# First expert's products among the gates and turnings of an eight-expert layer

**Profiler page.** One profiled execution on the slowest core, in us unless ns is written; L12 is line 12 of the kernel. 1 busy time (PEld: TensorE's weight loads), 2 busy tenths in 40 slices (PEclk: granted clock), 3 DMA queues, 4 the chain that ended last, 5 costly groups with the idle time before them and its releaser, 6 DMA issues. The chain is left out here.

```text
span 2338.6 us, 30387 instructions
## 1 busy us (share of the span) xinstructions
PE 2269.0 (97%) x10960; PEld 1832.4 (78%) x10960; DVE 1180.3 (50%) x2058; ACT 989.8 (42%) x2598; POOL 860.1 (37%) x710
## 2 busy tenths in 40 slices
PE   7999999999999999999999998999999999998999
PEld 5888888888888886777977675667888888886887
DVE  6332323142323348996144445676666666667222
ACT  5534344344444346555366555554443344433000
POOL 3332222313133226774033321434544445443341
PEclk9999999999999999999999999999999999999999
DMA  4121111102021112221011102121101111101110
GB/s 156 33 63 37 41 46 32 54 24 65 17 68 32 32 55 68 73 58 41 14 28 28 28 1 72 59 63 37 46 27 35 30 46 46 28 14 50 41 54 36
DMA packets 56269, 104.05 MB, mean 44 GB/s; under 512 B 7617, under 2 KB 9153, under 8 KB 56001
## 3 DMA queue, kind: packets, MB, share of 16 engines
q1 hardware_dynamic: 51088, 91.20, 13.1%
q0 software_dynamic: 5040, 11.01, 1.7%
HBM read 100.09 MB, written 2.10 MB: 44 GB/s over the span
## 5 line engine op out<-in xcount | busy, mean ns | idle before, releaser
L71 PE MATMUL ps<-all_xn_hi,l_wq_hi 128*128 128x512 f32 x608 | 248.8, 409 | 3.0 <-POOL l_wq_lo L1590 2.8
L71 PE MATMUL ps<-l_wo_hi,l_heads_hi 128*128 128x512 f32 x608 | 248.5, 409 | 1.6 <-DVE l_heads_lo L2252 1.1
L75 PE MATMUL ps<-all_xn_lo,l_wq_hi 128*128 128x512 f32 x608 | 241.1, 396 | 0.0
L74 PE MATMUL ps<-all_xn_hi,l_wq_lo 128*128 128x512 f32 x608 | 240.4, 395 | 0.0
L74 PE MATMUL ps<-l_wo_hi,l_heads_lo 128*128 128x512 f32 x608 | 238.0, 391 | 0.0
L75 PE MATMUL ps<-l_wo_lo,l_heads_hi 128*128 128x512 f32 x608 | 237.7, 391 | 0.0
L825 POOL TENSOR_TENSOR all_h<-all_h,l_recip 128x512 f32<-128x512 f32 x64 | 66.6, 1041 | 323.6 <-DVE l_recip L1097 320.9
L1763 ACT ACTIVATE all_h<-all_h,l_neg_max 128x128 f32<-128x128 f32 x256 | 99.8, 392 | 178.5 <-DVE l_neg_max L1846 178.5
L1087 DVE TENSOR_TENSOR all_h<-ps,l_bias 128x512 f32<-128x512 f32 x64 | 44.2, 690 | 239.2 <-PE ps L894 172.3
L1604 POOL TENSOR_TENSOR l_q<-l_straight,l_crossed 128x512 f32<-128x512 f32 x64 | 83.2, 1300 | 159.4 <-DVE l_crossed L1801 158.6
L71 PEld LDWEIGHTS ps<-all_xn_hi,l_wq_hi 128*128 128x128 f32 x608 | 114.6, 188 | 31.9 <-POOL l_wq_lo L1590 6.2
(11 more groups left out here) (292 smaller groups left out, 5694.2 us busy)
## 6 DMA issues: line engine op xcount, KB each, us to landing
l_stage<-in_l_wq SPq DMA_DIRECT2D x76, 256.0 KB, 2.6
l_stage<-in_l_wo SPq DMA_DIRECT2D x76, 256.0 KB, 2.6
l_stage<-in_l_wv SPq DMA_DIRECT2D x43, 256.0 KB, 2.7
l_stage<-in_l_wk SPq DMA_DIRECT2D x43, 256.0 KB, 2.7
moe_stage<-in_experts SPq DMA_DIRECT2D x32, 256.0 KB, 2.7
glu_w<-in_glu_w POOLq DMA_DIRECT2D x28, 256.0 KB, 3.0
glu_scales<-in_glu_scale SPq DMA_DIRECT2D x7, 512.0 KB, 3.7
glu_stage<-in_glu_w POOLq DMA_DIRECT2D x7, 512.0 KB, 4.1
```

What stands on the lines that cost most here:

```text
L71: ins = nc.tensor.matmul(out, wh, xh, start=first, stop=False)
L74: nc.tensor.matmul(out, wl, xh, start=False, stop=False)
L75: return nc.tensor.matmul(out, wh, xl, start=False, stop=last)
```

**Old kernel.**

| what | value |
|---|---|
| median of three runs | 2340.89 us (2340.64 to 2343.32) |
| the profiled execution | 2340.33 us, span 2338.6 us, granted clock 0.994 |
| TensorE matmul busy | 2269.0 us, 97% of the span |
| VectorE busy | 1180.3 us, 50% |
| ScalarE busy | 989.8 us, 42% |
| GpSimd busy | 860.1 us, 37% |
| the layer of experts | from about 2136 us to the end |

**Task.**

```python
def _L3_ffn_ref(x, gate_w, expert_w):
    TOP_K = 2
    E = gate_w.shape[-1]                       # 8
    logits = jnp.einsum('bsh,he->bse', x, gate_w)
    topv, topi = jax.lax.top_k(logits, TOP_K)
    w = jax.nn.softmax(topv, axis=-1)
    onehot = jax.nn.one_hot(topi, E, dtype=x.dtype)
    w_e = jnp.einsum('bske,bsk->bse', onehot, w)
    out = jnp.einsum('bsh,eho,bse->bso', x, expert_w, w_e)
    return out
...
x = x + _L3_ffn_ref(_layernorm(x, axis=-1), L3_ffn_gate_w, L3_ffn_expert_w)
```

**Modification.** On TensorE, twelve products for each of tiles 0, 1 and 2 of the first expert follow the gates of the first half, tile 3 follows the turning of the second half, and tile 4 follows the gates of the second half; then the logits are turned, and the rest follows. These early products wait for no count of `added`. The logits move to banks 4 and 5. The loop over pairs of experts on TensorE becomes straight code. GpSimd gives itself the first count of `w_free`, so that it splits the first expert's weights when they have landed. On VectorE, the low part of the second half of `xn` (`vector_low`) is made after the copy of the first half's logits.

```diff
--- before.py
+++ after.py
@@ -204,6 +204,9 @@
             v.wait_ge(self.before.turned, odd - HB + 1)
             nc.vector.tensor_scalar(G.h[:, odd % HB, :], G.x[:, odd, :], G.mean_var[:, odd, 0:1],
                                     G.rstd[:, odd:odd + 1], ALU.subtract, ALU.mult).then_inc(self.odd_made, 1)
+
+    def vector_low(self, v):
+        nc, G = self.nc, self.G
         for tile in range(HB, B):
             cols = slice(tile * P, (tile + 1) * P)
             v.wait_ge(self.hi_done, tile - HB + 1)
@@ -491,7 +494,7 @@
     E = d["experts"].shape[0]
     E2 = 2
     NP = E2 * C
-    STAGES = 4
+    STAGES, LOGITS = 4, HB
     with ExitStack() as ctx:
         t = Tiles(nc, ctx, "moe", G.stretch)
         stage = t.sb("stage", [P, STAGES, D])
@@ -534,6 +537,7 @@
         @block.gpsimd
         def _(pool):
             pool.sem_inc(stage_free, STAGES)
+            pool.sem_inc(w_free, 1)
             pool.wait_ge(small_in, 32)
             nc.gpsimd.tensor_copy(gate[0][:], gate_raw[:]).then_inc(gate_split, 1)
             pool.wait_ge(gate_split, 1)
@@ -557,33 +561,44 @@
 
         @block.tensor
         def _(pe):
-            pe.sem_inc(w_free, 1)
+            def gates(hf):
+                for c in range(C):
+                    last = product(nc, G.ps[0:E, LOGITS + hf, :], at(gate, ALL, c),
+                                   at(G.xn, ALL, c, slice(hf * HALF, (hf + 1) * HALF)), c == 0, c == C - 1)
+                last.then_inc(logits_done, 1)
+
+            def expert(e, tile):
+                if tile == 0:
+                    pe.wait_ge(w_ready, (e + 1) * C)
+                if e or tile > HB:
+                    pe.wait_ge(added, e * B + tile + 1)
+                for c in range(C):
+                    last = product(nc, G.ps[:, tile, :], at(G.xn, ALL, c, slice(tile * P, (tile + 1) * P)),
+                                   at(w, ALL, e % E2, slice(c * D, (c + 1) * D)), c == 0, c == C - 1,
+                                   w_free if tile == 0 and c == 0 else None)
+                last.then_inc(projected, 1)
+
             pe.wait_ge(gate_split, 2)
             pe.wait_ge(norm.before.lo_done, HB)
-
-            for hf in range(2):
-                if hf == 1:
-                    norm.tensor(pe)
-                    pe.wait_ge(norm.lo_done, HB)
-                for c in range(C):
-                    last = product(nc, G.ps[0:E, hf, :], at(gate, ALL, c),
-                                   at(G.xn, ALL, c, slice(hf * HALF, (hf + 1) * HALF)), c == 0, c == C - 1)
-                last.then_inc(logits_done, 1)
+            gates(0)
+            for tile in range(HB - 1):
+                expert(0, tile)
+            pe.wait_ge(logits_out, 1)
+            norm.tensor(pe)
+            expert(0, HB - 1)
+            pe.wait_ge(norm.lo_done, HB)
+            gates(1)
+            expert(0, HB)
             pe.wait_ge(logits_out, 2)
             for tile in range(B):
                 last = nc.tensor.transpose(G.ps[:, B - 1, tile * E:(tile + 1) * E],
                                            logits_turned[:, tile * P:(tile + 1) * P], G.ident[0:E, 0:E])
             last.then_inc(logits_done, 1)
-            with pe.Fori(0, E // E2) as g:
-                for e in range(E2):
-                    pe.wait_ge(w_ready, g * NP + (e + 1) * C)
-                    for tile in range(B):
-                        pe.wait_ge(added, g * (E2 * B) + e * B + tile + 1)
-                        for c in range(C):
-                            last = product(nc, G.ps[:, tile, :], at(G.xn, ALL, c, slice(tile * P, (tile + 1) * P)),
-                                           at(w, ALL, e, slice(c * D, (c + 1) * D)), c == 0, c == C - 1,
-                                           w_free if tile == 0 and c == 0 else None)
-                        last.then_inc(projected, 1)
+            for tile in range(HB + 1, B):
+                expert(0, tile)
+            for e in range(1, E):
+                for tile in range(B):
+                    expert(e, tile)
 
         @block.scalar
         def _(a):
@@ -603,8 +618,10 @@
                 v.wait_ge(route, done[0])
 
             for hf in range(2):
+                if hf == 1:
+                    norm.vector_low(v)
                 v.wait_ge(logits_done, hf + 1)
-                nc.vector.tensor_copy(logits_turned[:, hf * HALF:(hf + 1) * HALF], G.ps[0:E, hf, :]
+                nc.vector.tensor_copy(logits_turned[:, hf * HALF:(hf + 1) * HALF], G.ps[0:E, LOGITS + hf, :]
                                       ).then_inc(logits_out, 1)
             v.wait_ge(logits_done, 3)
             v.wait_ge(small_in, 32)
```

**Estimate beforehand.** TensorE was taken to bound the kernel; 7.5 us lost plus 1.7 us of clock made 9.2 us gained, less 0.3 us for the early splitting, giving 2332.0 us, range 2329.5 to 2335.5 us.

**Outcome.** About level: a run takes 0.36% less time than it did.

The changed kernel takes 2332.78 us (median, 2331.53 to 2336.52), the kernel before 2341.2 us in the same series (2340.64 to 2344.8). The ratio of the two is 0.9964, with a 95% interval of 0.9954 to 0.9973: 8.4 us faster, between 6.3 and 10.8 us.

The account below looks back on a forecast made before the run.

Parts of the forecast that it names:

- the sum: TensorE, start of the expert layer: 7.5 us lost plus 1.7 us of lower clock, 9.2 us gained by filling the waits.
- 1.7 us for the clock over the expert products: TensorE's first 8 us of expert products: granted clock averages only 0.79, which costs 1.7 us.
- 7.5 us for all else: TensorE, 2139.09 to 2152.16 us: 7.5 us lost beyond gate products 2.8, transposes 2.4 and the logits wait 0.4 us.
- the measured 13.1 us: TensorE's time from 2139.09 us, after the first half's gate products, to its first expert product at 2152.16 us.
- The condition: First expert's weights, needed by 2139 us: GpSimd starts near 2117 us, takes four times 2.6 us, ready near 2128 us.
- Routing: VectorE, before the second expert: begins some 6.5 us later, gets shorter with GpSimd idle; if still slow, 2336 us.
- A term that missed: Attention's end: the early splitting may slow small steps there, put at 0.3 us.
- A straight instruction stream that starves TensorE: TensorE's straight expert code: waiting 1.4 us for instructions in each of eight experts loses 11.2 us, giving 2343 us.

**Why the prediction was right.**

The forecast was 2332.0 us, with 2329.5 to 2335.5 us as range; 2332.78 us was measured, against 2341.2 us before.

**The cause.** The forecast was that TensorE loses 9.2 us at the start of the expert layer, in waits and by a lower clock, and that products of the first expert put there win it back. Before, TensorE went from gate products to transposes, to gate products, to transposes and to the first expert, waited at each change (2.47, 1.40, 0.77 and 0.37 us), and its granted clock fell from 1.00 to between 0.68 and 0.79 (it went between its levels of 2.4 and 1.2 GHz). Sixty products of the first expert, 14 us that have to be done anyway, now stand in these waits. From the first gate product to the last expert product the trace shows 197.33 us before and 188.21 us after: 9.12 us less, where the sum said 9.2 us. Of the four waits 0.37 us is left.

**The two parts of it.** In a run of the old order, sixteen useless products in two of the waits, with all useful work left where it was, kept the granted clock at 1.00 and shortened this stretch by 3.51 us (2338.76 us for the kernel, ratio 0.9985, 0.9975 to 0.9994). That is the clock's part: 0.7 us in the transposes, 1.3 us in the gates, 1.5 us in the first expert products. The other 5.6 us (9.12 - 3.51) are gaps that now hold useful work: with the useless products in place, the two filled gaps were 2.67 and 2.13 us and the one before the turned logits 0.94 us, and of these 5.7 us the changed kernel has 0.1 left. The forecast had put 1.7 us for the clock over the expert products and 7.5 us for all else, which it described as waits; 2.0 us of them were gates and transposes at the lower clock. The sum did not suffer, because it took the work at full clock away from the measured 13.1 us, and so counted waiting and slow work alike.

**The condition.** The forecast said that the first expert's weights would be split near 2128 us, ahead of 2139 us, if GpSimd began when they landed. They were, at 2127.7 us; TensorE began with them at 2139.39 us without a wait. With the new order but the split started by TensorE's signal, TensorE waited 4.32 us for them, its first twelve expert products ran at the lower clock, and the kernel took 2340.34 us, ratio 0.9991 (0.9982 to 1.0001) to the kernel before. So neither part carries the gain. The early split alone, in the old order, gave 3.3 us by the ratio of all runs (0.9986, 0.9976 to 0.9995; median 2337.27 us beside 2342.04 us). The order alone gave nothing clear of the noise in the times, and 2.0 us in the traced stretch.

**Routing.** It was said to start 6.5 us later and still to end in time, since GpSimd would no longer work beside it. It started 6.9 us later in the traces, 6.5 us counted from the first gate product, and took 5.3 us instead of 10.45 us; VectorE's first sum was done at 2164.8 us, ahead of the second expert, whose products begin at 2167.6 us. By an estimate from these figures, with the old 10.45 us that first sum would have ended near 2169.9 us and TensorE would have idled some 2.3 us; that was not run. The Trainium skill, "SBUF — State Buffer", section "Who interferes with whom", says that VectorE and GpSimd share one pair of ports, and that `tensor_scalar`, `copy` and `cast` in their two-port modes, and `tensor_tensor` with both inputs in SBUF where GpSimd reads SBUF too, can hold each other up with GpSimd. The traces agree: the cast in the routing took 1.24 us beside GpSimd and 0.20 us without, the small `tensor_scalar` of the norm 1.04 and 0.17 us.

**A term that missed.** The early split was charged 0.3 us for disturbing the attention's end, which made the forecast gain 8.9 us. From a common transpose there to the first gate product the trace has 25.49 us before (2110.67 to 2136.16) and 25.53 us after (2111.09 to 2136.62): 0.04 us. Of the small steps of the norm, the `tensor_scalar` took 0.23 instead of 0.17 us beside GpSimd, and the reciprocal at 2127.76 us came just behind GpSimd's end at 2127.68 us, with 0.16 us in both kernels.

**The other side.** A straight instruction stream that starves TensorE, 2343 us, was named as the strongest way to a slower kernel. There was no such wait: with the loop put back for six of the eight experts the stretch from the first gate product to the last expert product is 188.21 us, the same as in straight code, and the kernel took 2333.31 us. Leaving the loop out is no part of the gain either.

**What stays open.** The median moved by 8.4 us, the traced stretch by 9.12 us. The part ahead of it, the same code, began the gates at 2136.16 us in the one profile and 2136.62 us in the other, and as late as 2138.8 us in the one with useless products, so the 0.7 us between the two can't be put down to anything. The early split alone and the useless products were not run together; their traces overlap, as both shorten the transposes and the second gates by the same 2.0 us. The later place of the low part on VectorE and the other banks of the logits were not run alone; they are in every run with the new order.

**What to carry to other kernels.**

Look for an engine that changes between small dependent steps at the start of a long stage, and move work of that stage that must be done anyway into its waits; count what the waits cost in clock as well, here 3.5 of 9.1 us. Then check when the inputs of the moved work are ready: here the new order gave nothing clear of the noise until GpSimd began to split the weights some 15 us earlier (at 2117.5 us, not 2133.0 us). Moving an off-path helper's work also changes whom it disturbs, so read the durations of the small steps of the engine beside it, with and without it.

**What the runs showed that was not expected.**

The lower clock came after several short waits, not only after one long one. With waits of 0.91, 1.88, 0.77 and 0.37 us TensorE ran its transposes and gates at full pace and then fell to 0.43 us a product in the first expert products, 2149.3 to 2152.6 us: this is the old order with the early split. With sixteen useless products in two of the waits, and 0.43, 0.27, 0.77 and 0.38 us left, it did not fall at all. After one wait of 4.32 us, in the new order with the late split, twelve products ran at the lower level. The Trainium skill, "TensorE: Matmul & The Clock Gate", section "What's actually happening", gives 1.2 and 2.4 GHz as the two levels of the clock, set by how busy TensorE has been lately. The trace agrees, with 0.43 us between products at the lower level and 0.234 us at the upper, 1.8 to 1.
